# Three cross attentions: scaling the next group's tokens ahead of rounding the turned outputs

### What is the reference?

```python
xn = (x - mean) / sqrt(var + eps)            # the scaling: one factor and one shift a token
q, k, v = xn @ Wq, y @ Wk, y @ Wv            # 16 heads of hd = 64 or 32 columns
a = softmax(q @ k.T * hd ** -0.5)            # 128 x 77 or 128 x 128 for each head and batch
o = (a @ v)                                  # 128 tokens x 16 * hd columns
x = x + o @ Wo + bo
```

### Which lines change?

In ScalarE's list the call of `normed` in a group's first slot moves from behind `turn_outputs` and the late projections to the place in front of `turn_outputs`. The late projections are empty in such a slot. No other engine's list changes.

```diff
                 turn_maxima(b - 1)
             for kind, tile in A.jobs_at(b, late=False):
                 project(ahead, kind, tile)
+            if ahead < NG and b % GB == 0:
+                normed(name, A.residual, ahead, A.last_turn)
             if b >= 4:
                 turn_outputs(b - 4)
             for kind, tile in A.jobs_at(b, late=True):
                 project(ahead, kind, tile)
-            if ahead < NG and b % GB == 0:
-                normed(name, A.residual, ahead, A.last_turn)
             if ahead + 1 < NG and b % GB == 1 and A.prepare is not None:
                 prepared(A, ahead + 1)
```

### Where does the old version spend its time?

The page is one execution under the profiler, slowest core; times in us unless marked ns, Lnnn a source line. Parts: engine busy times, 40 slices in busy tenths (PEclk is TensorE's granted clock), DMA queues, the critical chain, the costliest instruction groups (busy, mean ns, idle before and its releaser), DMA issues.

```text
span 1347.0 us, 37780 instructions
## 1 busy us (share of the span) xinstructions
PE 1013.5 (75%) x15068; PEld 752.0 (56%) x15068; DVE 900.1 (67%) x2420; ACT 727.3 (54%) x1479; POOL 616.6 (46%) x575
## 2 busy tenths in 40 slices
PE   3788587889899565678995768998749975776774
PEld 2465376556678344255774536775547853555663
DVE  4667554787787896688995567785744466766432
ACT  5776454765655534555543555656435574764321
POOL 2566624354446343264453245561370546657133
PEclk9888588999999776778986877896969995987787
DMA  3321222210000101000001000000032112100122
GB/s 97 91 82 52 74 61 72 64 32 19 26 26 19 38 18 36 20 18 11 3 4 40 1 1 3 3 4 1 13 98 84 57 37 73 41 32 28 50 79 75
DMA packets 59721, 53.24 MB, mean 40 GB/s; under 512 B 10590, under 2 KB 47966, under 8 KB 59358
## 3 DMA queue, kind: packets, MB, share of 16 engines
q1 hardware_dynamic: 53777, 41.62, 10.5%
q0 software_dynamic: 4096, 8.40, 2.0%
q10 hardware_dynamic: 1679, 0.81, 0.2%
HBM read 33.90 MB, written 16.25 MB: 37 GB/s over the span
## 4 chain that ended last, share of the span: by engine, by line
PE 45%; DVE 28%; ACT 11%; issue 7%; POOL 6%; DMA 3%; POOLq 1%; ACTq 0%; DVEq 0%; SPq 0%
PE psum L671 19%; PE psum L1174 6%; DVE area L1831 5%; PE psum L1192 5%; PE psum L794 3%; POOL sorted_in L2746 2%; PE psum L834 2%; DVE stats L1812 2%; ACT area L1261 2%; ACT xn L1285 2%; DVE area L1988 2%; PE psum L678 2%; DVE negm L1967 1%; DVE area L2088 1%; DVE area L1974 1%
## 5 line engine op out<-in xcount | busy, mean ns | idle before, releaser
L1261 ACT ACTIVATE area<-psum 128x512 bf16<-128x512 f32 (+4 forms) x278 | 144.9, 541 | 205.3 <-PE psum L834 136.3
L1831 DVE TENSOR_TENSOR area<-psum,area 128x512 bf16<-128x512 f32 (+3 forms) x270 | 159.5, 620 | 53.0 <-ACT area L1261 51.5
L2616 POOL TENSOR_TENSOR area<-area 77x1024 bf16<-77x1024 f32 x64 | 120.0, 1892 | 75.6 <-ACT area L1435 75.6
L2472 DVE TENSOR_TENSOR area<-area 128x512 bf16<-128x512 f32 x106 | 73.0, 691 | 97.1 <-ACT area L1729 68.4
L1174 PE MATMUL psum<-xT_hi,moe 128*128 128x128 bf16 x848 | 110.3, 229 | 9.2 <-DVE xT_lo L1831 4.5
L2572 POOL TENSOR_TENSOR moe<-stage,moe 128x512 bf16<-128x512 f32 x47 | 54.9, 1169 | 123.3 <-ACT moe L1256 123.2
L1435 ACT ACTIVATE area<-psum 77x1024 f32<-77x1024 f32 (+1 forms) x96 | 92.8, 1017 | 30.9 <-PE psum L794 30.9
L1192 PE MATMUL psum<-moe,area 128*128 x1272 | 104.3, 223 | 1.0 <-DVE area L2481 0.9
L2624 POOL TENSOR_SCALAR_AFFINE_SELECT area<-area 128x1024 bf16<-128x1024 bf16 x64 | 73.9, 1173 | 66.6 <-DVE area L1974 55.3
L1967 DVE TENSOR_REDUCE negm<-psum 128x4 bf16<-128x308 f32 (+1 forms) x192 | 95.2, 538 | 7.1 <-PE psum L764 6.9
L2565 POOL TENSOR_SCALAR rstd<-moments 128x4 f32<-128x4 f32 (+1 forms) x49 | 12.8, 261 | 180.4 <-DVE moments L1816 180.2
(11 more groups left out here) (246 smaller groups left out, 3043.4 us busy)
## 6 DMA issues: line engine op xcount, KB each, us to landing
area<-sorted_in SPq DMA_DIRECT2D x22, 256.0 KB, 3.4
sorted_out<-area SPq DMA_DIRECT2D x22, 256.0 KB, 2.3
stage<-in_w_L0m SPq DMA_DIRECT2D x16, 256.0 KB, 2.6
stage<-in_w_L2m SPq DMA_DIRECT2D x16, 256.0 KB, 2.6
stage<-in_w_L3m SPq DMA_DIRECT2D x16, 256.0 KB, 2.6
sorted_in<-area SPq DMA_DIRECT2D x2, 1472.0 KB, 7.2
stage<-in_w_L2a SPq DMA_DIRECT2D x8, 320.0 KB, 3.3
stage<-in_w_L1x SPq DMA_DIRECT2D x6, 320.0 KB, 3.3
```

The costliest lines, as they stand in the source:

```text
L1261: ins = act.activation(out, bank, ACT.Copy)
L1831: ins = dve.tensor_tensor(out, bank, high, ALU.subtract)
L2472: dve.tensor_tensor(R.HL[u], R.HF[u], upper(R.HF[u]), ALU.subtract).then_inc(K.tile_split, tiles.one())
L2616: pool.tensor_tensor(A.PL[n % 4][0:A.L], A.PF[n % 4][0:A.L, :].rearrange("p (h q) -> p h q", h=8), A.PH[n % 4][0:A.L], ALU.subtract).then_ ...
```

### How fast was the old version?

| | |
|---|---|
| time, median of 3 runs | 1347.73 us (1344.21 to 1348.94) |
| the profiled execution | 1348.83 us, span 1347.0 us |
| mean granted TensorE clock | 0.834 |
| TensorE busy | 1013.5 us (75%) |
| VectorE busy | 900.1 us (67%) |
| ScalarE busy | 727.3 us (54%) |
| GpSimd busy | 616.6 us (46%) |
| chain that ended last | TensorE 45%, VectorE 28%, ScalarE 11%, issue 7%, GpSimd 6%, DMA 3% |

### What was expected?

It took a chain across engines as the bound, with TensorE and VectorE both waiting for ScalarE in six slots. Removing the waits gives 6 x 2.2 = 13 us, plus 1 us for faster transposes: 1334 us, range 1327 to 1341.

### Did it help?

The kernel takes 1323.78 us (median of 8 runs, 1319.14 to 1327.2) where the kernel before takes 1346.38 us in the same comparison (8 runs, 1344.2 to 1348.94). The profiled execution of after took 1321.93 us, its span is 1320.2 us, and its mean granted TensorE clock is 0.845 instead of 0.834.

What follows compares the result with a forecast made beforehand.

Steps and rivals of the forecast that it cites:

- nearly all of it would reach the end: Six first slots of groups: other engines also idle there, so 6 x 2.2 = 13 us of the 13.9 us waits is gained.
- the scaling fits into ScalarE's idle time even in the tightest slot: ScalarE before the turned outputs come: scaling of 1.64 us goes into idle time of 1.80 us, 1.58 in the tightest slot.
- the rounding would come at most 0.1 us later: ScalarE in the changed slots: with scaling moved ahead, rounding of the outputs is delayed by at most 0.1 us.
- the path runs over TensorE there: Group's first slot: one chain changes engines, and TensorE's turning of the tokens, last in its slot, waits 2.31 us for ScalarE.
- The last term of the forecast's sum: TensorE's four token transposes, 0.65 us before the wait and 1.08 after: a shorter gap may spare part, 1 us added.
- The rival named in it: Three attentions: busier TensorE granted 3% lower clock over roughly 600 us, costing some 18 us; slower by over 0.3%: chance 0.04.

### Why was the prediction wrong in size and right in kind?

**The main cause.** The kernel takes 16 batches in four groups, and a slot is one turn of its loop over them. In a group's first slot TensorE turns the outputs of one batch, waits, and turns the next group's tokens. It waited 2.31 us because ScalarE rounded the outputs and scaled the tokens in that order. The change moves the scaling into idle time of ScalarE and the wait is gone in six slots, 13.9 us. The wait also made TensorE's clock fall from 2.4 to 1.2 GHz, so that in the four slots that had come to it at full clock the work behind it ran at half speed for 3.4 to 6.3 us, where after the change it runs at full speed. That is 7.9 us, and 8.8 us with the small rest in the two other slots. Together the six slots of the profiled executions gave 22.7 us, and the medians differ by 22.6. With matmuls put into the gap and ScalarE's old order kept, the kernel took 1334.09 us against 1345.34 us, and the six slots gave back 8.80 us: that is the clock's part alone (the time's interval, 7.0 to 13.9 us less, holds it).

**What held.** The forecast said that the change acts in six slots, that each had the same wait of 2.31 us, and that nearly all of it would reach the end, 13 us. In the slots the waits of 13.9 us went in full, and none was handed on to another engine: VectorE, which had stood idle for 3.55 us in such a slot, then stood idle for 0.73 us. It said that the scaling fits into ScalarE's idle time even in the tightest slot, and that the rounding would come at most 0.1 us later: in that slot the rounding starts 0.69 us behind TensorE's first transpose of the outputs, where it started 0.70 us behind it before. With 38 further matmuls in the same six slots the new order took 1334.36 us and the old one 1334.09: with TensorE's wait filled, the order is worth nothing in the time, so the path runs over TensorE there, as assumed.

**The step that failed.** The last term of the forecast's sum was mis-sized. It added 1 us for slower matmuls behind the wait, on the words that four transposes take 0.65 us before the wait and 1.08 us after it, and that a shorter gap may spare part of that. It had the effect and not its cause, as it didn't name the clock, and the size was off almost ninefold: 8.8 us, where 1 us was said. The step counted the four transposes alone, 0.43 us a slot, which would be 2.6 us in six, took less than half of that, and left out what followed. The trace of the kernel before shows how long the low clock lasts: the granted clock is 0.50 from 298.2 us to 305.0 us in the first of the slots. Behind the transposes the matmuls that make the values took 1.71 us of the chain, where they took 1.04 after the change, and the score matmuls 2.48 where they then took 1.46. It also treated the gap as made shorter where it was removed; with half of the scaling moved, so that a gap of about 1.5 us remains, the clock still fell in three of the four slots and the kernel took 1339.6 us, 5.7 us less than the kernel before.

**The rival named in it.** A busier TensorE would be granted a lower clock over these attentions, and the kernel would end near 1352 us. The opposite happened: the mean granted clock went from 0.834 to 0.845 in the profiled executions, and it was 0.827 to 0.842 in 16 executions of the kernel before and 0.839 to 0.845 in ten of the kernel after. In the six slots the wait had brought the clock down, not the work. (The rival's price of 18 us stood on 600 us of attention; the three stretches named ahead of it are 545 us long, which makes it 16 us.)

**The range.** 1327 to 1341 us allowed for 7 us from the clock at most, beside 13 us for the waits. Counted in the trace of before, the low stretches behind the four gaps are 5.5, 3.4, 6.3 and 5.5 us long, 20.7 us in sum; at half speed they can hold up to 10.3 us. That bound gives 1346.4 - 13.9 - 10.3 = 1322 us as the low end, and the measured 1323.8 us lies above it.

### What carries over to other kernels?

A wait on TensorE is priced by the wait and by the stretch of low clock behind it: read the granted clock by the microsecond from the gap to where it rises again, and take up to half of it, as far as the chain there runs over matmuls. Slots that already come to the gap at low clock give back little more than the wait (2.7 and 2.8 us here, for a wait of 2.31), so count the two kinds apart. Where an engine has idle time in front of an operation that waits for TensorE, work that TensorE itself will wait for belongs in that idle time, if its inputs are ready.

### What did the runs show of the hardware that was not expected?

A gap of 2.31 us on TensorE was enough for the granted clock to fall from 1.00 to 0.50 in each of the four slots that came to it at full clock, in three of them inside the gap and in one just behind it (at 349.4 us, the gap having ended at 349.18). It stayed low for 6.8 us, in that one for 3.4 us. Some 2.3 us a slot of matmuls that nobody needs kept the clock at 1.00 in these slots and made the kernel 11.3 us faster (7.0 to 13.9). With a gap of about 1.5 us it fell in three of the four; what sets the fourth apart wasn't tried. The length of a wait doesn't settle it alone. In the kernel before, a wait of 1.67 us that ended at 800.2 us left the clock at 1.00 for the next 6.6 us. And at 673.7 us the clock fell for 3.4 us although no wait in the 3.5 us ahead of it was longer than 0.36 us: TensorE had spent 2.6 us of them on 96 matmuls of one column each.
